# Softmax denominator matmuls gathered behind the scores of each head, in an eight-core transformer block

### What is the reference?

```python
sim = einsum('bhij: q, k') * 8.0          # causal, the first 64 rows free among themselves
attn = softmax(where(mask, neg, sim), axis=-1)
out = einsum('bhij,bjd->bhid', attn, v)   # heads joined, then @ Wout
Wq1, Wq2 = quantize(W1), quantize(W2)     # clip(round(W / (mean|W| + eps)), -1, 1)
ffn = relu(xn @ Wq1.T + b1) @ Wq2.T + b2
y = x + attention(xn) + ffn
```

### What was edited?

Within a head, the denominator matmuls of the previous head no longer stand between its scores and value products. They are issued in one run after the scores and the null-key scores of the head, right before the null term of the denominators. In the tail behind the last head, the value products come first and the denominators after them. No matmul is added, removed or changed in shape.

```diff
             for c in range(hd["NC"]):
                 emit_score_chunk(hd, c)
                 if c < pNC:
-                    emit_den_chunk(prev_hd, c)
                     emit_av_chunk(prev_hd, c)
             emit_nulls(hd)
             if prev_hd is not None:
+                for c in range(pNC):
+                    emit_den_chunk(prev_hd, c)
                 emit_den_null(prev_hd)
                 tavp = emit_av_null(prev_hd)
...
     for c in range(prev_hd["NC"]):
+        emit_av_chunk(prev_hd, c)
+    for c in range(prev_hd["NC"]):
         emit_den_chunk(prev_hd, c)
-        emit_av_chunk(prev_hd, c)
     emit_den_null(prev_hd)
     blk_tail[prev_hd["B4"]] = emit_av_null(prev_hd)
```

### What did one profiled run look like?

One profiled execution on the slowest core, in us unless ns is written; L12 is line 12 of the kernel. 1 busy time (PEld: TensorE's weight loads), 2 busy tenths in 40 slices (PEclk: granted clock), 3 DMA queues, 4 the chain that ended last, 5 costly groups with the idle time before them and its releaser, 6 DMA issues.

```text
span 2534.2 us, 20279 instructions; the slowest of 8 cores (2509.4 to 2534.2 us)
## 1 busy us (share of the span) xinstructions
PE 1803.9 (71%) x5609; PEld 578.8 (23%) x5609; DVE 451.0 (18%) x1488; ACT 655.3 (26%) x1251; POOL 153.0 (6%) x201
## 2 busy tenths in 40 slices
PE   0222677889998645546464899996298898998996
PEld 0111222222222101101010122221243343343342
DVE  1445434333222111111111100000100101101000
ACT  0000222334343333323332444442021020020020
POOL 2000000000000111111111100000000000000000
PEclk9666665566555555555555555555599799797898
DMA  4222223312232344443433300001512312312213
GB/s 94 52 54 53 77 77 95 99 56 55 81 120 85 103 119 104 104 112 100 116 84 99 83 5 1 0 0 57 164 34 75 99 51 76 100 51 75 83 49 122
DMA packets 184270, 194.22 MB, mean 77 GB/s; under 512 B 114142, under 2 KB 152288, under 8 KB 183136
## 3 DMA queue, kind: packets, MB, share of 16 engines
q10 hardware_dynamic: 42624, 97.14, 12.8%
q1 hardware_dynamic: 126240, 51.40, 8.5%
q0 software_dynamic: 15296, 44.38, 6.0%
HBM read 139.26 MB, written 29.49 MB: 67 GB/s over the span
## 4 chain that ended last, share of the span: by engine, by line
PE 55%; DMA 26%; DVE 8%; issue 6%; ACT 3%; ACTq 1%; POOL 1%; DVEq 0%; SPq 0%; POOLq 0%
PE pav L869 9%; PE psim L1096 9%; PE pwork L835 8%; DMA wtout<-wqbf 7%; PE psim L788 7%; PE psim L1120 5%; PE pwork L1120 4%; DMA w1qt<-wtout 3%; DMA w2qt<-wtout 3%; PE psim L1011 3%; DMA ktok<-kvT_sb 2%; DMA xnTg<-xnt 2%; DMA xbufB<-x 2%; PE pwork L788 2%; DMA wstage<-W 1%
## 5 line engine op out<-in xcount | busy, mean ns | idle before, releaser
L788 PE MATMUL psim<-qhatT,khsT 64*128 64x512 bf16 (+3 forms) x515 | 271.1, 526 | 272.8 <-ACT attnT L801 269.7
L801 ACT ACTIVATE attnT<-psim,negC 128x512 bf16<-128x512 f32 (+3 forms) x515 | 304.5, 627 | 488.2 <-PE psim L788 143.8
L869 PE MATMUL pav<-attnT,v_sb 128*64 128x512 bf16 (+3 forms) x640 | 355.9, 556 | 0.0
L835 PE MATMUL pwork<-attnT,dind 128*2 128x512 bf16 (+3 forms) x640 | 325.2, 508 | 0.0
L1096 PE MATMUL psim<-xnTg,W1B 128*128 128x512 bf16 x1024 | 240.6, 379 | 16.4 <-ACT h1full L1111 16.4
L1111 ACT ACTIVATE h1full<-psim,b_sb 128x512 bf16<-128x512 f32 x128 | 86.7, 687 | 627.0 <-PE psim L1096 557.5
L1120 PE MATMUL psim<-w2ring,h1full 128*128 128x512 bf16 x512 | 167.6, 412 | 6.5 <-DMA w2ring<-w2qt 6.5
L1120 PE MATMUL pwork<-w2ring,h1full 128*128 128x512 bf16 x512 | 167.9, 412 | 0.0
L788 PEld LDWEIGHTS psim<-qhatT,khsT 64*128 64x128 bf16 x515 | 51.4, 100 | 468.5 <-issue 466.7
L869 PEld LDWEIGHTS pav<-attnT,v_sb 128*64 128x64 bf16 x640 | 80.8, 126 | 229.8 <-issue 221.8
L1096 PEld LDWEIGHTS psim<-xnTg,W1B 128*128 128x128 bf16 x1024 | 99.0, 98 | 140.1 <-issue 22.9
(11 more groups left out here) (141 smaller groups left out, 1298.5 us busy)
## 6 DMA issues: line engine op xcount, KB each, us to landing
wstage<-W ACTq DMA_DIRECT2D x128, 512.0 KB, 3.8
w2ring<-w2qt SPq DMA_DIRECT2D x32, 512.0 KB, 3.6
w2ring<-w2qt ACTq DMA_DIRECT2D x32, 512.0 KB, 3.6
xbufA<-x POOLq DMA_DIRECT2D x16, 512.0 KB, 4.9
w1qt<-wtout POOLq DMA_DIRECT2D x32, 256.0 KB, 4.7
w2qt<-wtout POOLq DMA_DIRECT2D x32, 256.0 KB, 4.9
xbufB<-x POOLq DMA_DIRECT2D x32, 256.0 KB, 3.9
wstage<-Wq ACTq DMA_DIRECT2D x8, 512.0 KB, 4.3
```

Of the source, the lines that this page charges most:

```text
L788: cc=cc, po=po: tt.matmul(ring_ap2(slot, 0, 128, 0, w), khsT[po:po + 64, c * 128:(c + 1) * 128], qhatT[po:po + 64, bp, cc, j0 * 128:j0 * 1 ...
L801: ts_=ts_: s.activation(attnT[:, ts_, c, j0 * 128:j0 * 128 + w], ring_ap2(slot, 0, 128, 0, w), AF.Exp, bias=negC[:, 0:1]),
L835: ts_=ts_: tt.matmul(pwork[0:2, 512 + j0 * 128:512 + j0 * 128 + w], dind[:, 2 * p:2 * p + 2], attnT[:, ts_, c, j0 * 128:j0 * 128 + w], sta ...
L869: w=w: t.matmul(pav[po:po + 64, j0 * 128:j0 * 128 + w], v_sb[:, c, :], attnT[:, ts_, c, j0 * 128:j0 * 128 + w], start=(c == 0), stop=False ...
```

### How long did it take before?

| | |
|---|---|
| time, median of 3 | 2543.61 us (2541.73 to 2550.98) |
| time of the profiled execution | 2535.71 us |
| its span, slowest core | 2534.2 us (the cores: 2509.4 to 2534.2) |
| TensorE busy | 1803.9 us, 71% |
| ScalarE busy | 655.3 us, 26% |
| VectorE busy | 451.0 us, 18% |
| granted clock, mean by core | 0.646 to 0.653 |
| denominator matmuls (L835) | 640, 325.2 us busy, 508 ns each |
| value products (L869) | 640, 355.9 us busy, 556 ns each |

### Faster or slower?

Faster: a run takes 5.8% less time than it did.

| | before | after |
|---|---|---|
| median | 2544.13 us (10 runs) | 2393.46 us (9 runs, 2386.82 to 2409.88) |
| ratio | | 0.9421, 95% interval 0.9397 to 0.9445 |
| span of the profiled execution | 2534.2 us | 2396.8 us |
| TensorE busy | 1803.9 us | 1578.1 us |
| granted clock, mean by core | 0.646 to 0.653 | 0.713 to 0.723 |

A forecast was written before the change was run, and what follows sets the result against it. Heads with weight units were taken as bound by ScalarE's exponentials and weight units in series, later heads by TensorE at clock 0.50. With 38 us from the former and a few from earlier blocks: 2502 us, 8 in 10 between 2445 and 2528.

The forecast's parts named there:

- In the second regime order changes nothing: the same matmuls, the same TensorE time.: From 1500 to 1700 us, weight work done, TensorE is busy throughout at clock 0.50; no gain from the new order.
- The clock as a side chance: Stretches left with scores and value products load the array more densely; clock may leave 0.50, up to 60 us; one in five.
- 6 x 5 + 2 x 7 - 8 x 0.7 = 38 us: About 16 heads with second-pass weight units: savings of 5 us (12 chunks) or 7 (16), less 0.5 to 1 per odd-previous head.
- The earlier blocks may give a few us.: Blocks before the heads with second-pass weight units: a gain of a few us.
- The way to slower,: Burst delays odd heads by its whole 5.6 us, even heads win nothing: 8 x 5.6, about 2588 us; slower 0.05.
- the eleven denominators: About eleven denominators leave a head's exponential phase, spaced 0.52 us or less: some 5 us with 12 chunks, 7 with 16.

### Why was the prediction wrong?

**The main cause.** The gain of 150.7 us (2544.13 to 2393.46 us) is mainly one of TensorE's clock. Before, scores that read 64 of the 128 rows stood between denominators and value products that read all 128, and the granted clock was 0.51 of full speed over the last 294 us of the attention, that is almost always at the lower level of 1.2 GHz, although TensorE was busy for 293.95 of them. The change gathers the denominators into runs of matmuls that all read 128 rows; inside such a run the clock goes to 2.4 GHz, and in the last heads it mostly stays there, so that the same stretch takes 181 us at clock 0.88.

Two runs tie this to the rows. With the denominators in their runs, but each reading 64 rows, the clock stayed at 0.50 to 0.51 and only 0.5% was won (ratio 0.9951); below, this is the kernel with the runs at half clock. With the old order and scores that read all 128 rows, the clock of the last heads was 0.97 and 8% were won (ratio 0.9195). The kernel before shows the same in its own trace: after 281 us at 0.50 the clock goes to 1.00 in the short tail that has no scores. The columns that were varied made no difference: denominators with 128 in place of 2 in the old order left the time (ratio 1.0015), and value products with 2 in place of 64 left the gain (ratio 0.9415).

The Trainium skill, "TensorE: Matmul & The Clock Gate", section "What's actually happening", says that the gate follows how busy TensorE has been recently. By the profile's busy time this case does not agree: 293.95 of 294 us busy at clock 0.51.

**"In the second regime order changes nothing: the same matmuls, the same TensorE time."** This is the step that failed. In the heads behind the weight work TensorE was the limit, and the forecast took the durations of its matmuls as fixed. That stretch gave 113 of the 137 us by which the profiled spans differ. With the change in these heads alone the kernel took 2429.82 us (ratio 0.9559). Nor was the time the same at one clock: in a run of like matmuls at half clock the weight load does not show in the spacing, 0.43 us from start to start, where neighbours of different shape stand 0.52 to 0.57 apart. The kernel with the runs at half clock took 278 us for this stretch in place of 294. The Trainium skill, "TensorEngine Tiling (Array Packing)", section "Key Properties", says that a change of tiling mode drains the engine. The spacings fit that, but no view here shows the mode of a matmul.

**The clock as a side chance.** The forecast gave one chance in five to a rise of the clock, of up to 60 us, and named the stretches left with scores and value products, which load the array more densely. The clock did rise, but by another mechanism: the rise begins inside the denominator runs, the part that was held to be the lightest load. When the 16 denominators of each late head were simply issued a second time as a run in the old order, 176 matmuls of added work, the kernel still became faster (2476.85 us, ratio 0.9737). The size was bounded too low: a stretch of 294 us in which TensorE is busy throughout would take about 170 us at 0.88 in place of 0.51, by an estimate that scales its length with the clock, so more than 100 us lay in it.

**"6 x 5 + 2 x 7 - 8 x 0.7 = 38 us" for the heads with weight units.** The mechanism was right, the size was not. With the runs kept at half clock, block 2 went from 552 to 542 us and the first heads of block 3 from 186 to 176, 20 us in all. The head from which the eleven denominators were read belonged to block 3, with 16 chunks; in a head of 12 chunks TensorE has only seven left when ScalarE resumes, about 3 us of denominators. VectorE's wait for ScalarE fell by that much, from 13.69 to 10.70 us, in the heads of 12 chunks, and by 5.1 us, from 20.17 to 15.10, in those of 16. Six times 3.0 and twice 5.1 are 28 us; 20 were won, so the eight other heads, whose logarithm waits for the run, cost about 1 us each.

**"The earlier blocks may give a few us."** They lost. With the runs at half clock, block 1 ended at 742 us in place of 722. The logarithm now waits for the run after every pair of heads, 120.0 us over the kernel where it had been 12.5. In the changed kernel most of it is won back, with more time at the higher clock: block 1 ends at 729 us, and the waits are 90.0 us. So the order alone was worth about 0.5%, some 12 us, with the hidden weight loads in it; the rest of the 5.8% came with the clock. That split is not exact, since in the kernel with the runs at half clock the higher clock lasted less long in the first two blocks than in the kernel before.

**The way to slower,** odd heads late by the whole run and even heads winning nothing, did not occur. In two neighbouring heads of block 2 at half clock, the one lost 1.5 us (42.14 in place of 40.65) and the other won 2.4 (35.99 in place of 38.35).

**What stays open.** The runs tell rows from columns, from order and from gaps. They do not tell how the rows are counted, or what makes the clock fall again. Runs of 64 rows alone kept it low, so it is not enough that neighbours read the same number of rows; whether a change between 64 and 128 adds to it was not tested apart. The data of the two deciding kernels differ from those of the kernel before, since one adds the scores of two heads and the other leaves half of the keys out of the sums. Smaller runs, or runs elsewhere in a head, were not tried.

### What carries over to other kernels?

Before a stretch is called bound by TensorE, read its granted clock beside its busy share: here a stretch that was busy throughout at 0.5 took 181 us in place of 294 when the order of its matmuls was changed. In this kernel the matmuls to look for were those that read 64 of the 128 rows; keeping like matmuls of 128 rows together raised the clock, and so did filling the rows, though that run computed another attention. And count the chunks of the very head from which a saving is read before multiplying it.

### What did the runs show of the hardware that was not expected?

- A stretch 100% busy kept the clock at 0.51 for 294 us; 128-row scores in the same order took it to 0.97.
- Runs of two-column denominators of 128 rows raised the clock; the same runs over 64 rows did not (0.50 to 0.51).
- A run whose weight loads showed (0.52 to 0.54 us apart) raised the clock too.
- Adding 176 matmuls to a stretch bound by TensorE shortened it from 294 to 235 us.
